# Four stages of a graph network with steps moved between queues, and a softmax with one transfer per table

## The chip, the core and the metric

The kernel runs on one core of one Trainium2 chip. The metric is the device time of one execution, in microseconds (us): 4871.87 us is the median of three runs of the kernel before (4869.02 to 4874.77). The engines are TensorE (PE in the profile, its weight loads PEld), VectorE (DVE), ScalarE (ACT), GpSimd (POOL) and SyncE (SP), which here only issues transfers.

## What is computed

The reference works on a graph of 50,000 nodes with 128 features and 25,000 edges, sorted by their target. All is float32. Four blocks follow one another, each with a residual and a layer norm behind it:

```python
edge_index = jnp.stack([src, dst])
x = _layernorm(x + sage(x, edge_index))           # two convolutions with means over incoming edges, relu between
x = _layernorm(x + attention(x, edge_index))      # 8 heads, own loop for each node, projection, layer norm
x = _layernorm(x + mlp(x, agg(edge_attr_128)))    # 3 layers, layer norm, residual
x = _layernorm(x + rounds(x, edge_attr_26))       # 2 rounds: edge MLP, sum per target, gated update of the nodes
# attention, for each edge and head (h = x @ lin_w.T):
logits = leaky_relu(a_src[src] + a_dst[dst], 0.2)
e = exp(logits - segment_max(logits, dst)[dst]);  alpha = e / segment_sum(e, dst)[dst]
agg = segment_sum(h[src] * alpha, dst)
```

A layer norm takes the mean and the variance over the 128 features of a node, so it needs a sum of squares for each row.

## The kernel before

Nodes lie in 98 groups of 512, edges in 49 groups of 512; a group is four tiles of 128. Because edges are sorted by target, sums over a target's edges are running sums along the edge row that a gate sets back to zero where the target changes (the table `keep_row`, 1 where the edge has the target of the one before, else 0).

The work is cut into ten stages: preparation, `hidden_nodes`, `sage_first`, `sage_second`, `scores`, `softmax`, `attend`, `last_nodes`, and two rounds of `edge_round`. Each is a `Phase` that ends with a barrier over all engines. Inside a stage every engine has its own program, written out by hand: a loop over half-steps `h`. In each half-step an engine goes through its steps in the order in which they are written, and each step belongs to the node group `n = h - lag` or, in every second half-step, to the edge group `k` for which `edge_at(h, lag)` (in `attend`: `at(h, lag)`) gives a number. So the lag says how many half-steps later a step is done, and the place in the loop says what it stands behind on its engine. Between the engines there are semaphores only: `wait_ge` for data, `need` for a buffer that must have been read, `landed` and `reusable` for transfers.

What the change touches, stage by stage:

- `sage_first` (L488). DVE adds a bias to PE's sum (`v`, L697), later makes `v2` (L715); ACT squares `v`, `v2` and a third output `u` (L653 to L664), one operation of 128x512 each; DVE sums the squares of one half-step in one TENSOR_REDUCE of 128x1536 (L693); ACT takes the root (`std`, L642), DVE the reciprocal (L705) and scales. The class `Deviation` (L459) holds these tiles. Its method `sum_squares` (L470 to L478), which the other stages use, lets ACT square four tiles of 128x128 one after the other, each with its row sum (`accum_out`), so that no reduction is needed.
- `sage_second` (L731). For each edge group DVE makes `rows` (L953), the target rows of x; PE turns them (`ps_x`, L119), ACT copies them (`rowsT`, L892), PE multiplies them with the attention vector (L838, again into `ps_x`, one bank for both), and DVE makes `dst_logit` (L912). In PE's loop these two steps stand ahead of the node groups' W1 (L842), `v` (L848), W2 (L853) and W3 (`u`, L858).
- `scores` (L959) makes the logits of all edges and heads, and beside them a gated update of the node groups.
- `softmax` (L1123) lays the 25,088 edges out as 16 chunks x 8 heads on 128 partitions, 1568 columns each: 128x1568, 803 KB a table. It loads four tables (logits, own logits, and the gate row twice, shifted by one) in 16 pieces each from SP and POOL, makes two "bars" from the gates, runs segmented scans over them, and stores two tables in 16 pieces each from SP and ACT.
- `attend` (L1255). At the end of a group DVE multiplies `v3` with the last-edge mark times the reciprocal deviation (`rows`, L1456); SP stores them. ACT's loop holds squares (L477), copies (`x2T`, L1361), roots (L1374) and the relu steps (`hid`, L1378, L1382).
- `last_nodes` (L1468): gates and update of the nodes, a squared value (ACT, L1564) and its row sums (DVE TENSOR_REDUCE, L1583).
- `edge_round` (L1605), first round only: DVE runs a scan that counts the edges of a target (`count`, L1824), right behind the scan of target rows and ahead of the node update.

## Time and profile before

| | us |
|---|---|
| median of 3 runs | 4871.87 (4869.02 to 4874.77) |
| the profiled execution | 4869.6 |
| its span, first to last instruction | 4867.8 |
| mean granted TensorE clock | 0.944 |

| stage | from, us | length, us | PE busy | DVE busy | ACT busy | clock |
|---|---|---|---|---|---|---|
| sage_first | 191.0 | 847.5 | 749.1 | 715.5 | 408.7 | 0.97 |
| sage_second | 1038.5 | 769.9 | 595.9 | 489.5 | 541.1 | 0.89 |
| scores | 1808.4 | 420.6 | 406.1 | 397.6 | 271.7 | 0.98 |
| softmax | 2229.0 | 120.5 | 4.0 | 70.0 | 4.3 | 0.50 |
| attend | 2349.5 | 563.4 | 443.2 | 510.2 | 368.8 | 0.94 |
| last_nodes | 2912.9 | 470.8 | 407.3 | 443.4 | 305.6 | 0.97 |
| edge_round, first | 3383.7 | 732.1 | 679.9 | 515.5 | 252.8 | 0.98 |

Preparation and `hidden_nodes` end at 191.0 us, and the second round fills the rest from 4115.8 us. The stages don't overlap, since each ends with a barrier; within a stage the busy times of the engines overlap.
### The profile page before, as it was taken

To read this page: it belongs to the slowest core of one execution; us is meant where nothing else is said; L and a number is where in the kernel's file an instruction comes from. 1 tells how busy PE (TensorE), PEld (TensorE's weight loads), DVE (VectorE), ACT (ScalarE), POOL (GpSimd) and SP (SyncE) were. 2 spreads that over 40 slices of the span, in tenths; PEclk is the share of its full clock that TensorE was granted. 3 is DMA by queue.
4 is the path that set the end of the run, shared out by engine and by line. 5 is a ranking of instruction groups with operands and counts; after the bars stand their busy time and mean duration, and the time that the engine had idled before them with its cause. 6 is when DMAs were issued, how large, how long until landed. Compare 5 with 4: busy or idle time off the path is not lost. (4 is left out here: it accounts for less than half of the span.)

```text
span 4867.8 us, 64505 instructions
## 1 busy us (share of the span) xinstructions
PE 4141.6 (85%) x17636; PEld 2513.8 (52%) x17636; DVE 3786.7 (78%) x6230; ACT 2449.2 (50%) x7096; POOL 2133.0 (44%) x1949
## 2 busy tenths in 40 slices
PE   7699999967777769992488878887999997999997
PEld 4477777755555545551255545554444443444443
DVE  4488888866666659996799979998777775777775
ACT  3355555547777766662366666664333332333332
POOL 2477777745444437761000002323333331566664
PEclk9899999989888889996799989998999998999998
DMA  8777777756666646662576644554323232434342
GB/s 275 249 222 225 224 225 224 225 157 188 176 175 175 175 131 203 205 205 67 146 202 193 196 137 159 173 172 147 86 77 85 77 84 61 114 109 120 109 120 59
DMA packets 591040, 772.94 MB, mean 159 GB/s; under 512 B 72945, under 2 KB 305026, under 8 KB 590686
## 3 DMA queue, kind: packets, MB, share of 16 engines
q1 hardware_dynamic: 528014, 640.01, 43.1%
q0 software_dynamic: 59040, 125.44, 9.2%
q10 hardware_dynamic: 3632, 3.37, 0.2%
q8 instruction: 149, 2.44, 0.2%
q14 instruction: 205, 1.68, 0.1%
HBM read 498.59 MB, written 275.47 MB: 159 GB/s over the span
## 5 line engine op out<-in xcount | busy, mean ns | idle before, releaser
L141 POOL DMA_INDIRECT round_at_src<-x,map_src x392 | 435.7, 1111 | 476.1 <-PE round_ps_t L119 364.9
L133 POOL DMA_INDIRECT second_at_src<-h,of_src_s x196 | 228.2, 1164 | 373.0 <-PE second_ps_s L119 299.7
L141 POOL DMA_INDIRECT scores_at_src<-x,map_src x196 | 273.8, 1397 | 154.0 <-PE scores_ps_s L119 63.6
L154 POOL MEMSET nodes_minus_half<- 128x4 f32 x1 | 0.1, 102 | 667.0 <-POOLq L38 667.0
L1514 POOL TENSOR_TENSOR nodes_rstd<-nodes_shifted,nodes_minus_half 128x4 f32<-128x4 f32 x98 | 135.7, 1384 | 331.0 <-DVE nodes_shifted L1586 331.0
L1776 ACT ACTIVATE round_hid<-round_ps_hid,cols_s 128x512 f32<-128x512 f32 x196 | 124.1, 684 | 309.6 <-PE round_ps_hid L1729 309.6
L1845 DVE TENSOR_TENSOR_SCAN round_total<-round_keep,round_total,round_hid 128x512 f32<-128x512 f32 x192 | 236.1, 1270 | 49.2 <-ACT round_hid L1776 49.2
L133 POOL DMA_INDIRECT first_at_dst<-in_x,of_dst_s x196 | 223.0, 1138 | 59.9 <-issue 59.9
L148 POOL DMA_INDIRECT h<-first_rows,of_goal_s x196 | 200.7, 1024 | 81.4 <-issue 58.8
L133 POOL DMA_INDIRECT first_at_src<-in_x,of_src_s x196 | 192.5, 982 | 71.0 <-issue 59.4
L148 POOL DMA_INDIRECT out<-round_res,of_goal_s x196 | 197.6, 1008 | 56.9 <-issue 56.6
L936 DVE TENSOR_TENSOR second_out<-second_ps_u,pair 128x1024 f32<-128x1024 f32 x98 | 119.6, 1221 | 110.1 <-PE second_ps_u L858 110.1
L1725 PE MATMUL round_ps_hid<-round_dstT,w_mw 128*128 128x512 f32 x392 | 202.3, 598 | 0.0
L1794 ACT ACTIVATE round_update<-round_update_in,gate_bias 128x512 f32<-128x512 f32 x98 | 70.7, 722 | 259.8 <-DVE round_update_in L1873 259.8
L1726 PE MATMUL round_ps_hid<-round_srcT,w_mw 128*128 128x512 f32 x392 | 200.8, 594 | 0.0
L858 PEld LDWEIGHTS second_ps_u<-w_W_uv,second_hid 128*128 128x128 f32 x784 | 153.0, 195 | 73.3 <-issue 57.8
L858 PE MATMUL second_ps_u<-w_W_uv,second_hid 128*128 128x256 f32 x784 | 186.5, 381 | 0.0
L1321 PE MATMUL attend_ps_w<-w_W_uv,attend_hid 128*128 128x256 f32 x392 | 110.8, 431 | 87.3 <-ACT attend_hid L1378 87.3
L477 ACT ACTIVATE attend_dev_square<-attend_out 128x128 f32<-128x128 f32 x392 | 115.6, 297 | 137.5 <-DVE attend_out L1402 137.5
L693 DVE TENSOR_REDUCE first_dev_var<-first_dev_square 128x12 f32<-128x1536 f32 x104 | 179.6, 1727 | 1.3 <-ACT first_dev_square L664 1.2
L477 ACT ACTIVATE second_dev_square<-second_v 128x128 f32<-128x128 f32 x588 | 174.5, 301 | 4.5 <-DVE second_v L947 1.5
L119 PE MATMUL second_ps_x<-ident,second_rows 128*128 128x128 f32 x196 | 42.6, 356 | 152.6 <-DVE second_rows L953 152.6
(386 smaller groups left out, 12957.1 us busy)
## 6 DMA issues: line engine op xcount, KB each, us to landing
x<-first_x SPq DMA_DIRECT2D x196, 256.0 KB
h<-hidden_h POOLq DMA_DIRECT2D x98, 260.0 KB, 4.6
hidden_xT<-in_xT SPq DMA_DIRECT2D x98, 256.0 KB, 4.6
first_xT<-in_xT SPq DMA_DIRECT2D x98, 256.0 KB, 2.9
second_x<-x SPq DMA_DIRECT2D x98, 256.0 KB, 3.4
x<-second_x SPq DMA_DIRECT2D x98, 256.0 KB
scores_x_in<-x SPq DMA_DIRECT2D x98, 256.0 KB
x<-scores_x SPq DMA_DIRECT2D x98, 256.0 KB, 2.5
```

Source lines behind the costliest of these rows:

```text
L133: pool.indirect_dma_start(out=rows[:, u, :], out_offset=None, in_=table, in_offset=bass.IndirectOffsetOnAxis(ap=index[:, QUAD * n + u:QUAD ...
L141: pool.indirect_dma_start(out=rows[:, u, :], out_offset=None, in_=table, in_offset=bass.IndirectOffsetOnAxis(ap=column(QUAD * n + u), axis ...
L148: pool.indirect_dma_start(out=table, out_offset=bass.IndirectOffsetOnAxis(ap=goal[:, QUAD * n + u:QUAD * n + u + 1], axis=0), in_=rows[:, ...
L477: last = act.activation(self.square[h % self.depth][:, at, :], value[:, j, :], ACT.Square, scale=ROOT, accum_out=self.var[(h + 1) % self.d ...
L693: dve.tensor_reduce(dev.var[h % 2][:, :], dev.square[(h - 1) % 2][:, :, :], mybir.AxisListType.X, ALU.add).then_inc(dev.var_done, 1)
L858: last = pe.matmul(ps_u[:, j, :, :], hid2[n % 2][:, j * P:(j + 1) * P], g.w["W3_uv"][:, :, :], start=True, stop=True)
L936: dve.tensor_tensor(out[n % 2][:, :, :, :].rearrange("p j k d -> p j (k d)"), ps_u[:, :, :, :].rearrange("p j k d -> p j (k d)"), g.pair[: ...
L1514: pool.tensor_tensor(rstd[:, n % 3, :], shifted[:, n % 3, :], minus_half[:, :], ALU.pow).then_inc(rstd_done, 1)
L1725: pe.matmul(ps_hid[m][:, :], w1[:, t, 0, c], dstT[k % 4][:, :], start=True, stop=False)
L1726: pe.matmul(ps_hid[m][:, :], w1[:, t, 1, c], srcT[k % 2][:, :], start=False, stop=False)
L1776: act.activation(hid[k % 2][m][:, :], ps_hid[m][:, :], ACT.Relu, bias=g.col[:, c:c + 1]).then_inc(hid_done, 1)
L1845: dve.tensor_tensor_scan(along(total[k % 2][m]), along(keep[k % 3]), along(hid[k % 2][m]), first, ALU.mult, ALU.add).then_inc(totalled, 1)
```

## The change

Six stages are touched.

- First convolution and node stage: the TENSOR_REDUCE of the squares on DVE goes, and ACT squares tile by tile with a row sum. DVE's steps get the waits on ACT and on its own earlier steps that the reduction had given them.
- Second convolution: PE turns the edge rows and multiplies them with the attention vector behind W2; the turn moves from lag 4 to 5, the product from 5 to 6, ACT's copy from 4 to 5 and to the end of its half-step, DVE's logits from 5 to 7, SP's loads and stores with them; the stage has one half-step more.
- Scores and softmax: a class `Gates` holds the two gate tables and their bars over both stages. SP loads the gate tables early in the scores stage, one transfer each; DVE makes the bars and the least values of the tables in half-steps 20 to 23. Softmax loads two tables and stores two, one transfer each; its bars and its four reductions go.
- Attention: the four tiles of `rows` are scaled copies on ACT, behind its squares; SP stores one half-step later.
- First edge round: the count scan moves to the end of DVE's step, behind the node update; SP's load of the gates waits for it.

Cut to its core (the waits that follow from the moves, and unpacking, left out):

```diff
--- sage_first
@@ scalar
-                    act.wait_ge(s.var_done, h - 1)
+                    need(act, dev.rstd_done, h - 3)
+                    if ok(n := h - 2):
+                        act.wait_ge(dev.squared[0], n + 1)
...
-                    act.activation(dev.tiles(h, 0), v[n % 2][:, :, :], ACT.Square, scale=ROOT).then_inc(dev.squared[0], 1)
+                    dev.sum_squares(act, h, 0, v[n % 2][:, :, :])
...
@@ vector
-                    dve.tensor_reduce(dev.var[h % 2][:, :], dev.square[(h - 1) % 2][:, :, :], mybir.AxisListType.X, ALU.add
-                                      ).then_inc(dev.var_done, 1)
                 if ok(n := h - 1):
                     dve.wait_ge(v_summed, n + 1)
+                    need(dve, x1_done, n - 1)
+                    need(dve, dev.squared[0], n - 1)
--- sage_second
@@ tensor
-                if (k := edge_at(h, 4)) is not None:
-                    pe.wait_ge(rows_done, k + 1)
-                    need(pe, logit_done, k)
-                    turn_tiles(pe, ps_x, rows[k % 2], g.ident).then_inc(rows_turned, 1)
-                if (k := edge_at(h, 5)) is not None:
-                    pe.wait_ge(rowsT_done, k + 1)
-                    pe.matmul(ps_x[:, :], g.att_dst[:, :], rowsT[k % 2][:, :], start=True, stop=True).then_inc(l_summed, 1)
...
                     pe.matmul(ps_2[:, :], g.w["W2"][:, :], hid1[n % 2][:, :], start=True, stop=True).then_inc(summed2, 1)
+                if (k := edge_at(h, 5)) is not None:
+                    pe.wait_ge(rows_done, k + 1)
+                    need(pe, logit_done, k)
+                    turn_tiles(pe, ps_x, rows[k % 2], g.ident).then_inc(rows_turned, 1)
+                if (k := edge_at(h, 6)) is not None:
+                    pe.wait_ge(rowsT_done, k + 1)
+                    pe.matmul(ps_x[:, :], g.att_dst[:, :], rowsT[k % 2][:, :], start=True, stop=True).then_inc(l_summed, 1)
                 if ok(n := h - 3):
@@ scalar
-                if (k := edge_at(h, 4)) is not None:
-                    act.wait_ge(rows_turned, k + 1)
...
                     dev.sum_squares(act, h, 2, v3[n % 2][:, :, :])
+                if (k := edge_at(h, 5)) is not None:
+                    act.wait_ge(rows_turned, k + 1)
+                    need(act, l_summed, k - 1)
+                    reusable(act, rowsT_stored, k)
+                    act.copy(rowsT[k % 2][:, :], ps_x[:, :]).then_inc(rowsT_done, 1)
@@ vector
-                if (k := edge_at(h, 5)) is not None:
+                if (k := edge_at(h, 7)) is not None:
                     landed(dve, goes_here, k)
                     dve.wait_ge(l_summed, k + 1)
--- scores
+                if h == 2:
+                    for tile, shift in ((gates.keep_up, 0), (gates.keep_down, 1)):
+                        row = g.keep_row[:, ds(shift, CHUNKS * gates.wide)].rearrange("o (c w) -> c o w", w=gates.wide)
+                        sp.dma_start(tile[:, :], row.broadcast_to([CHUNKS, HEADS, gates.wide])).then_inc(gates_here, 16)
...
+                if h == 20:
+                    dve.wait_ge(gates_here, 32)
+                    dve.tensor_scalar(gates.bar_up[:, :], gates.keep_up[:, :], 1.0, -LOW, ALU.subtract, ALU.mult)
...
+                if h == 22:
+                    dve.tensor_reduce(gates.least[:, 1, 0:1], gates.keep_up[:, :], mybir.AxisListType.X, ALU.min)
...
--- softmax
-            for c in range(CHUNKS):
-                s = ds(c * wide, wide)
-                sp.dma_start(chunk(score, c), g.logits[0:HEADS, s]).then_inc(logit_here, 16)
-                sp.dma_start(chunk(keep_up, c), g.keep_row[:, s].broadcast_to([HEADS, wide])).then_inc(keep_here, 16)
+            sp.dma_start(score[:, :], by_chunk(g.logits[0:HEADS, :], wide)).then_inc(logit_here, 16)
             sp.wait_ge(weights_done, 1)
-            for c in range(CHUNKS):
-                sp.dma_start(g.alpha[:, ds(c * wide, wide)], chunk(weight, c)).then_inc(stored, 16)
+            sp.dma_start(by_chunk(g.alpha, wide), weight[:, :]).then_inc(stored, 16)
...
+            act.dma_start(own[:, :], by_chunk(g.logits[HEADS:, :], wide)).then_inc(own_here, 16)
...
+            act.dma_start(by_chunk(g.own_alpha, wide), own_weight[:, :]).then_inc(own_stored, 16)
--- attend
@@ scalar
+                if (k := at(h, 9)) is not None:
+                    act.wait_ge(ending_done, k + 1)
+                    reusable(act, stored, k)
+                    for j in range(QUAD):
+                        last = act.activation(rows[k % 2][:, j, :], v3[k % 2][:, j, :], ACT.Copy, scale=ending[k % 2][:, j:j + 1])
+                    last.then_inc(rows_done, 1)
@@ vector
-                    dve.tensor_tensor(rows[k % 2][:, :, :], v3[k % 2][:, :, :], per_node(ending[k % 2][:, :]), ALU.mult).then_inc(rows_done, 1)
--- last_nodes
-                    act.activation(square[n % 3][:, :, :], value[n % 3][:, :, :], ACT.Square, scale=ROOT).then_inc(squared, 1)
+                    for j in range(QUAD):
+                        last = act.activation(square[n % 3][:, j, :], value[n % 3][:, j, :], ACT.Square, scale=ROOT, accum_out=var[:, n % 3, j:j + 1])
...
-                    dve.tensor_reduce(var[:, n % 3, :], square[n % 3][:, :, :], mybir.AxisListType.X, ALU.add).then_inc(var_done, 1)
--- edge_round
+                    if not last_round:
+                        need(sp, counted, n - 2)
...
-                    if not last_round:
-                        need(dve, counted, n)
...
+                if not last_round and ok(n := k + 1):
+                    need(dve, counted, n)
+                    need(dve, cand_in_done, n - 2)
+                    first = end_of(count[(n - 1) % 3]) if n else 0.0
+                    dve.tensor_tensor_scan(along(count[n % 3]), along(keep[n % 3]), g.one[:, 0:1].broadcast_to([P, GROUP]), first,
+                                           ALU.mult, ALU.add).then_inc(counted, 1)
```

## Rows read from the trace of the kernel before

**Rows 1.** Costliest groups of the page: line, operation, count | busy us, mean ns | idle.

```profile
L693 DVE TENSOR_REDUCE first_dev_var<-first_dev_square 128x12 f32<-128x1536 f32 x104 | 179.6, 1727 | 1.3 <-ACT first_dev_square L664 1.2
```

**Rows 2.** Waits 500 to 900 us: us in total, times, longest.

```profile
DVE first_v L697 <- PE first_ps_v L584: 46.3, 25, 1.9
```

**Rows 3.** Timeline (start us, us), then window: length, PE busy, clock, DMA share, GB/s.

```profile
608.52 0.39 PE L584 MATMUL first_ps_v<-centre,first_xT 128*128 128x128 f32 x2
609.00 0.68 DVE L697 TENSOR_TENSOR first_v<-first_ps_v,row 128x512 f32<-128x512 f32 x1
500.00:900.00 400.00, 371.75 (x2657) 1.00 0.73 225
```

**Rows 4.** One line's instructions, 1200 to 1755 us: ns min/median/max, first and last start.

```profile
L953 DVE TENSOR_TENSOR second_rows<-second_v,second_dev_rstd x36: 678/684/685, 1209.9 to 1747.6; 128x512 f32<-128x512 f32 x36
```

**Rows 5.** Timeline of the second convolution; in brackets idle time before, and its releaser.

```profile
1401.64 1.23 DVE L936 TENSOR_TENSOR second_out<-second_ps_u,pair 128x1024 f32<-128x1024 f32 x1 [2.63 <-PE second_ps_u L858]
1403.03 1.14 DVE L947 SCALAR_TENSOR_TENSOR second_v<-second_out,second_dev_rstd,second_extra 128x128 f32<-128x128 f32 x4
1404.69 0.67 DVE L912 SCALAR_TENSOR_TENSOR second_dst_logit<-second_goes_on,second_ps_x 16x512 f32<-16x512 f32 x1
1410.43 1.11 PE L119 MATMUL second_ps_x<-ident,second_rows 128*128 128x128 f32 x4 [3.11 <-DVE second_rows L953]
1415.73 0.58 ACT L892 COPY second_rowsT<-second_ps_x 128x512 f32<-128x512 f32 x1
```

**Rows 6.** The same stage, PE, first and last of five early groups.

```profile
1093.81 0.66 PE L119 MATMUL second_ps_x<-ident,second_rows 128*128 128x128 f32 x4 [3.11 <-DVE second_rows L953]
1149.11 0.66 PE L119 MATMUL second_ps_x<-ident,second_rows 128*128 128x128 f32 x4 [3.11 <-DVE second_rows L953]
```

**Rows 7.** Windows: length, PE, PEld, DVE, ACT, POOL busy us, clock, DMA share, GB/s.

```profile
37.70:191.00 153.30, 135.22 (x590) 72.50 (x590) 74.80 (x197) 68.61 (x99) 53.37 (x98) 0.97 0.95 339
2000.00:2200.00 200.00, 200.00 (x829) 113.48 (x828) 197.50 (x293) 134.74 (x220) 135.96 (x95) 1.00 0.66 205
2228.00:2262.00 34.00, 0.00 (x0) 0.00 (x0) 0.23 (x2) 1.28 (x1) 16.47 (x32) 0.50 0.46 95
```

**Rows 8.** Timeline of softmax and of the attention stage's first load and use.

```profile
2261.82 0.98 DVE L1225 TENSOR_SCALAR soft_bar_up<-soft_keep_up 128x1568 f32<-128x1568 f32 x1 [32.71 <-DMA soft_keep_down<-keep_row]
2274.16 1.78 DVE L1201 TENSOR_REDUCE soft_ends<-soft_bar_up 128x1 f32<-128x1568 f32 x1
2337.36 8.77 ACTq L1173 DMA_DIRECT2D own_alpha<-soft_own_weight  x16
2349.52 0.35 SPq L1297 DMA_DIRECT2D attend_srcT<-x_srcT  x1
2352.23 2.07 PE L1328 MATMUL attend_ps_a<-attend_srcT,w_linT 128*128 128x512 f32 x2 [41.28 <-DMA attend_srcT<-x_srcT]
```

**Rows 9.** Timeline of the attention stage.

```profile
2703.08 1.99 PE L1321 MATMUL attend_ps_w<-w_W_uv,attend_hid 128*128 128x256 f32 x8 [1.04 <-ACT attend_hid L1378]
2706.63 1.89 PE L1321 MATMUL attend_ps_u<-w_proj_uv,attend_meanT 128*128 128x256 f32 x8
2709.55 1.22 DVE L1402 TENSOR_TENSOR attend_out<-attend_ps_u,pair 128x1024 f32<-128x1024 f32 x1
2713.56 3.57 PE L1321 MATMUL attend_ps_w<-w_W_uv,attend_hid 128*128 128x256 f32 x8 [2.03 <-ACT attend_hid L1378]
2724.74 1.99 PE L1321 MATMUL attend_ps_w<-w_W_uv,attend_hid 128*128 128x256 f32 x8 [1.04 <-ACT attend_hid L1378]
```

**Rows 10.** Timeline of the first edge round, ACT's scaled copies.

```profile
3509.76 1.14 ACT L1786 ACTIVATE round_res<-round_ps_t,valid_first 128x128 f32<-128x128 f32 x4
```

**Rows 11.** Waits 3100 to 3350 us.

```profile
PE nodes_ps_v L119 <- ACT nodes_vT L1560: 26.8, 55, 0.5
```

**Rows 12.** Waits 3450 to 4050 us, and the count scan among the groups there.

```profile
PE round_ps_t L126 <- DVE round_newT L1838: 26.3, 42, 0.6
L1824 DVE TENSOR_TENSOR_SCAN round_count<-round_keep,round_count,eps 128x512 f32<-128x512 f32 x41 | 52.4, 1279 | 0.0
```

More of the change, by code:

```diff
@@ L629, in _ @@
         def _(act):
+            act.wait_ge(dev.cleared, 2)
             for h in range(halves):
@@ L759, in sage_second @@
         block = ph.block()
-        halves = of + 7
+        halves = of + 8
         def ok(n):
@@ L956, in _, with __init__, sb, by_chunk @@
                     dve.tensor_tensor(x3[n % 2][:, :, :], v3[n % 2][:, :, :], per_node(dev.scale(h, 2)), ALU.mult).then_inc(x3_done, 1)
-def scores(nc, g, d):
+class Gates:
+    def __init__(self, nc, stack, wide):
+        def sb(name, shape):
+            return stack.enter_context(nc.sbuf_tensor(f"gates_{name}", list(shape), F32))
+        self.wide = wide
+        self.keep_up, self.keep_down, self.bar_up, self.bar_down = (sb(n, [P, wide]) for n in ("keep_up", "keep_down", "bar_up", "bar_down"))
+        self.least = sb("least", [P, 2, 2])
+def by_chunk(rows, wide):
+    return rows.rearrange("h (c w) -> c h w", w=wide)
+def scores(nc, g, d, gates):
     of, edges, t = g.groups, g.quads, 0
@@ L1120, in _, with softmax @@
                     dve.tensor_tensor(newT[n % 3][:, :], part[n % 3][:, :], cand[n % 3][:, :], ALU.add).then_inc(newT_done, 1)
-def softmax(nc, g, d):
+def softmax(nc, g, d, gates):
     wide = g.tiles * P // CHUNKS
@@ L1129, in softmax @@
     with Phase(nc, "soft") as ph:
-        (keep_up, keep_down, bar_up, bar_down, score, own, up, down, peak, weight, own_weight, total) = (ph.sb(n, [P, wide]) for n in (
-            "keep_up", "keep_down", "bar_up", "bar_down", "score", "own", "up", "down", "peak", "weight", "own_weight", "total"))
-        ends = ph.sb("ends", [P, 4])
+        score, own, up, down, peak, weight, own_weight, total = (ph.sb(n, [P, wide]) for n in (
+            "score", "own", "up", "down", "peak", "weight", "own_weight", "total"))
+        keep_up, keep_down, bar_up, bar_down = gates.keep_up, gates.keep_down, gates.bar_up, gates.bar_down
+        ends = ph.sb("ends", [P, 2])
         row, after = ph.sb("row", [1, 4, HEADS, CHUNKS]), ph.sb("after", [1, 2, HEADS, CHUNKS])
@@ L1179, in _ @@
                 for m in range(4):
-                    last = pe.transpose(ps_row[0:1, m * P:(m + 1) * P], ends[:, m:m + 1], g.ident[:, :])
+                    value = ends[:, m:m + 1] if m < 2 else gates.least[:, k, m - 2:m - 1]
+                    last = pe.transpose(ps_row[0:1, m * P:(m + 1) * P], value, g.ident[:, :])
                 last.then_inc(row_done, 1)
@@ L1195, in chain, with exchange @@
                 dve.wait_ge(step, done[0])
[L1197 removed]
+            def exchange(k, up_last, down_last, mix, join, empty):
                 dve.tensor_copy(ends[:, 0:1], up_last)
[L1200 to L1202 removed]
+                chain(dve.tensor_copy(ends[:, 1:2], down_last))
                 dve.sem_inc(scanned, 1)
@@ L1819, in _ @@
                     dve.tensor_tensor_scan(along(dstT[n % 4]), along(keep[n % 3]), along(ps_t[0]), first, ALU.mult, ALU.add).then_inc(dstT_done, 1)
-                    if not last_round:
-                        need(dve, counted, n)
-                        need(dve, cand_in_done, n - 2)
-                        first = end_of(count[(n - 1) % 3]) if n else 0.0
-                        dve.tensor_tensor_scan(along(count[n % 3]), along(keep[n % 3]), g.one[:, 0:1].broadcast_to([P, GROUP]), first,
-                                               ALU.mult, ALU.add).then_inc(counted, 1)
                 if last_round and ok(n := k - 3):
@@ L1937, in build @@
         sage_second(nc, g, d)
-        scores(nc, g, d)
-        softmax(nc, g, d)
+        with ExitStack() as shared:
+            gates = Gates(nc, shared, edges // CHUNKS)
+            scores(nc, g, d, gates)
+            softmax(nc, g, d, gates)
         attend(nc, g, d)
```

83 lines of the change are left out of this document (33 added, 50 removed).

## The prediction

> **What bounds the kernel now.** I read the stage windows first, then the waits inside each stage, then the timeline of one period, because the ten stages are closed by barriers and the share of busy time over the whole span says nothing of any one of them. A stage repeats one pattern 49 times (an edge group, two half-steps), so the question for each is which loop of waits closes the period. The reader should look for three things: whether the engine from which work is taken waits for somebody else (then nothing is gained), whether a wait comes back once per period (then it is worth itself times 49), and whether the start and the end of a stage are a chain (then every removed microsecond counts).
>
> **First convolution** (sums of squares from DVE to ACT). The removed reduction takes 1.73 us [rows 1], twice per edge group. In one half of the group it lies in front of a wait of 1.85 us for PE's sum v, seen 25 times in 400 us, once per group of 16.2 us [rows 2]: taking it away lengthens that wait and nothing else. In the other half DVE starts on v at 609.00, and PE's last piece of v ends at 608.52+0.39 = 608.91 [rows 3]: only 0.09 us can be gained there. So the period is held by PE's v, then DVE, then PE again. ACT takes over the sums in pieces, 12 of 128x128 for 3 whole ones per half; its next use (the deviation) came late only because it waited for the reduction, so there is room. I expect no gain per group. What does gain is the drain, where the last two or three halves are a chain reduction, root, reciprocal: 2 x 1.73, about **-4 us**. Bounds: -55 if the loop lets DVE's time through (below), +20 if ACT, now fuller, delays the rows that PE waits for by 0.4 us per group.
>
> **Second convolution** (edge rows turned behind W2 instead of at the head of the half). The period is 15.36 us ((1747.6-1209.9)/35 [rows 4]). PE sits idle 3.11 us each time for DVE's rows, then does the transposes, W1, v, W2 and u, and DVE's next output waits for that [rows 5]. While PE stood at full clock, the same loop took (1149.11-1093.81)/4 = 13.83 us [rows 6], and the four transposes 0.66 us against 1.11 us in the later one [rows 5, 6]: 1.53 us per group are the lower of the two clock levels behind that wait. After the change I follow the loop from an even output at T=0, with the distances of [rows 5]: its v3 starts at 1.39, the logits of the edges at 3.05 and end at 3.72. PE may now turn the rows (the single bank is free when DVE has read the logits) at 3.80, then u, 1.89 us as the same form takes in [rows 9], ending at 6.13; the odd output at 6.17; its v3 from 7.57 to 8.70; ACT's four squares to 9.93; ACT's copy of the turned rows, 0.58 us [rows 5], to 10.51; PE's attention product at 10.6 and u to 13.35; the next even output at 13.38. So 13.38 against 15.36 at full clock. Two waits of 1.8 and 1.1 us stand for the one of 3.1. Part of the low clock will stay: in the attention stage a PE wait of 2.03 us was followed by slow products in 5 of 18 periods, of which one stands [rows 9], and 0.27 of 1.53 is 0.4. That leaves -1.58 per group, x 49 = -77, and one more half-step in the drain, some 3 us, on the other side; a little is lost in the first groups, already at 13.83: **-72 us** by this count; with fewer slow stretches -91. I take **-80**. The new waits are the price: PE now waits on ACT's copy with the W2 of the next half queued behind it, and ACT's copy stands behind its squares. If that made the loop as long as 15.05 the gain would be 15 (rival D).
>
> **Scores** (gates added to DVE). PE is busy 200.00 of 200 us and DVE 197.50 [rows 7], so DVE has little slack and what it gets is paid once DVE's lead is used up. Added: two operations like the bar of 0.98 us and two reductions of 1.78 us [rows 8], which overlap a little, and a small one: 5.4 us. PE never waits in that stretch, so DVE runs ahead by something that hides a part; I estimate 1.5 us. Cost **+4**, bounds +1 (spread over four half-steps, all hidden but the reductions' rest) and +10 (nothing hidden, and 1.6 MB of extra loads delaying the stage's start by 4.7 us at the 339 GB/s of [rows 7]).
>
> **Softmax** (one transfer per table). Today DVE starts 32.71 us into the stage [rows 8], after 64 pieces issued by two queues; only 95 GB/s flow then, at a DMA share of 0.46 [rows 7]. Two tables of 803 KB are left instead of four. At the share's full value the same packets would give 206 GB/s, 7.8 us; at the 339 GB/s of the hidden stage 4.7. A first load of 256 KB was issued at 2349.52 and used at 2352.23 [rows 8], which puts the latency at 2.7-0.75 = 1.95. So 6.6 to 9.7; I take 8.5, a gain of 24.3. The two bars, 1.9 us, go to the scores; four reductions, 1.7 each, go too, 6.8. The stores: today 16 pieces issued from 2337.36 for 8.77 us, and the next stage's first load at 2349.52, 12.2 us later [rows 8]; one store needs 1.95 + 2.4 and the same end, 6 to 9: I take -5. Sum **-38**, bounds -41 and, at today's bytes per second and today's stores (32.71 x 1/2), -25.
>
> **Attention** (rows from DVE to ACT). DVE, the bound of the plain 10.48 us period (2703.08 to 2713.56 [rows 9]), loses 0.7 us. But ACT's four scaled copies, 1.14 us for four of the same form [rows 10], of which 1.05 until the next starts, come between its squares and its copy of x2T. From the output at 2709.55 to PE's w product at 2713.56 there are 4.01 us, and from w to the end of u (2703.08 to 2706.63+1.89) 5.44 [rows 9]: 4.01 + 1.05 + 5.44 + 0.03 = 10.53. ACT takes DVE's place as the bound and nothing is won: +0.05 x 48 = 2. The w product behind a wait of 2.03 us sometimes takes 3.57 instead of 1.99; the period then was 11.18 (2713.56 to 2724.74 [rows 9]), 0.70 more, because DVE hid the rest. Without DVE's cover all 1.58 count: 0.88 x 0.27 x 48 = 11. **+10**, bounds -34 (DVE's 0.7 come through) and +40. The Trainium skill, "ScalarE: Activation LUTs", section What ACT_TABLE_LOAD costs, gives 186 ns + 0.833 per element and about 93 more for a pointer operand, less 93 of overlap; by that, as an estimate, four copies hold ACT 1.17 us, 0.12 more per group than I count, and the sum would be some 6 us later.
>
> **Node stage** (one more reduction from DVE to ACT). PE waits 0.49 us for ACT's vT in each of 55 half-steps [rows 11]; ACT in turn waits for PE's gates. DVE is not in that loop, so its reduction of 0.7 us is free; ACT's pieces fall where it waited. **-1**, bounds -10 and +5.
>
> **First edge round** (count scan behind the update). PE waits for DVE's newT 42 times, 26.3 us, 0.63 each [rows 12]. The count scan, 1.28 us, stood ahead of newT and now stands behind everything; newT comes 1.28 earlier, more than the wait. What then decides is PE's own work; the scan delays the next group's candidate by 0.15, not waited for. 0.65 x 48 = **-31**, bounds -36 and -15 (half returns as a wait for the next turn).
>
> **Sum** against the profiled run of 4869.6 us: -4 -80 +4 -38 +10 -1 -31 = -140, so 4729.6. That run lies 2.3 under the median, 4871.9, and so the forecast is **4732**.
>
> **The rivals.** *B, the DVE time that is taken away was the bound after all:* the first stage then falls to PE's busy time, 371.75 of 400 us [rows 3], that is 16.2 x 0.07 x 49 = -55 in place of -4; the node stage loses PE's waits, 0.49 x 98 = -48 in place of -1; attention takes -34 in place of +10: 4732-51-47-44 = 4590. For it: DVE is the fullest engine of those stages. Against it: the 1.85 and 0.49 us waits. The Trainium skill, "VectorE: DVE Perf Modes", section Rules for kernel authors, calls a tensor_reduce on the hot path the slowest DVE operation and advises restructuring; here its 1.73 us lie under a wait of 1.85 [rows 1, 2], so the trace bears the price out and not the gain. *D, the second convolution's wait only changes its name:* PE waits for logits or for ACT's copy and the group falls to 15.05, -15 in place of -80: 4797. For it: the squares, the copy and the product stand in series there, and any slip counts in full. Against it: each has its measured length in the 13.38. *E, the single transfers move no more bytes per second, nor do the stores end sooner:* softmax gains 9 to 25 in place of 38, in the middle 17: 4753. For it: today's 95 GB/s at half a DMA share. Against it: the pieces, not the engines, limit it, since the share is 0.46. *C, slower:* the new, shorter waits of PE each bring the lower clock level in every period: attention then pays 1.58 a group on a loop without cover, 10.53+1.58 = 12.11 against 0.73 x 10.48 + 0.27 x 11.18 = 10.67, +70, and the second stage pays 1.34 at the rows and 1.6 at u, 13.38+2.9 = 16.3, +47: -4+47+4-38+70-1-31 = +47, 4919. It decides from the point where the two stages together lose over 69 us.
>
> **How the numbers follow.** Forecast 0.72, D 0.12, B 0.07, E 0.05, C 0.04. The bounds of the single costs, added as independent, give some 45 us to either side of 4732, more on the low side because B can come in part; D's 4797 is included. Range **4650 to 4800**; B and C, 0.11, and some of the forecast's tails lie outside. A change of over 0.2%, about 10 us, is what a measurement of this kernel tells from none: faster **0.94**, within **0.02**, slower **0.04**.
>
> **What would show it.** Right: windows of 690 us for the second convolution, 83 for softmax, 700 for the first edge round, 847 unchanged for the first, 471 for the nodes, 570 for attention; PE's waits on rows of 3.11 us gone, and new ones on ACT's copy of 1 us; DVE's wait for v in the first stage grown by about 1.7. Wrong: a first or node stage shorter by 30 us or more (B), an attention period under 10.3, a second stage still near 15 us, or DVE starting softmax 16 us in.

## The result and the profile after

The changed kernel takes 4745.71 us (median of four executions, 4739.89 to 4745.97) against 4873.32 us for the kernel before on the same chip: a ratio of 0.9735, 95% interval 0.9718 to 0.9752. Forecast were 4732 us and a range of 4650 to 4800. The profiled execution of the changed kernel took 4739.9 us, with a span of 4738.1 us against 4867.8 us, 129.7 us less.

Because each stage ends with a barrier, the spans split without a rest. Here are the windows of the changed kernel by stage; the columns are the window, its length, then busy us (count) of PE, PEld, DVE, ACT and POOL, the granted clock, the DMA share and GB/s:

```profile
200.21:1029.07 828.86, 745.75 (x5292) 624.70 (x5292) 545.67 (x1086) 571.23 (x2849) 612.75 (x588) 0.98 0.69 215
1029.07:1726.93 697.86, 542.00 (x2450) 362.86 (x2450) 494.90 (x988) 530.94 (x2511) 331.59 (x294) 0.97 0.66 190
1726.93:2149.45 422.52, 406.28 (x1666) 229.63 (x1666) 401.17 (x593) 270.36 (x442) 253.33 (x196) 0.98 0.63 199
2149.45:2232.29 82.84, 4.04 (x16) 2.53 (x16) 61.37 (x41) 4.30 (x3) 0.00 (x0) 0.50 0.15 39
2232.29:2818.75 586.46, 444.06 (x1470) 270.65 (x1470) 483.18 (x990) 425.97 (x2124) 0.00 (x0) 0.93 0.59 176
2818.75:3287.28 468.53, 406.21 (x1764) 232.73 (x1764) 385.11 (x686) 347.40 (x1177) 135.36 (x99) 0.98 0.49 166
3287.28:3987.18 699.90, 675.68 (x2058) 314.70 (x2058) 511.41 (x592) 247.37 (x490) 234.05 (x198) 0.98 0.29 82
```

| stage | before, us | after, us | change | forecast |
|---|---|---|---|---|
| first convolution, from its first load | 837.9 | 828.9 | -9.0 | -4 |
| second convolution | 769.9 | 697.9 | -72.0 | -80 |
| scores | 420.6 | 422.5 | +1.9 | +4 |
| softmax | 120.5 | 82.8 | -37.7 | -38 |
| attention | 563.4 | 586.5 | +23.1 | +10 |
| node stage | 470.8 | 468.5 | -2.3 | -1 |
| first edge round | 732.1 | 699.9 | -32.2 | -31 |
| stages not touched | 952.6 | 951.1 | -1.5 | 0 |

Three stages carry the gain (second convolution, softmax, first edge round), and attention gives some of it back. DVE lost 170 us of work in the first convolution alone (715.5 to 545.7) and the stage became 9 us shorter: the busy time of an engine says little.

**First convolution.** The waits between 500 and 900 us, as in [rows 2] (us in total, times, longest):

```profile
DVE first_v L696 <- PE first_ps_v L584: 125.2, 50, 3.5
PE first_ps_t L119 <- DVE first_x L709: 18.8, 25, 0.8
PE first_ps_g L576 <- DVE first_v L716: 9.5, 25, 0.4
```

DVE now waits 125.2 us for PE's v where it waited 46.3 [rows 2]: 79 us over 24.7 groups, 3.2 us of the 3.46 us that the two reductions took. PE's own two waits for DVE, once per group each, are what they were before:

```profile
PE first_ps_t L119 <- DVE first_x L710: 18.8, 25, 0.8
PE first_ps_g L576 <- DVE first_v L715: 9.5, 25, 0.4
```

The removed work became waiting.

**Second convolution.** One edge group on the timeline, as in [rows 5]:

```profile
1399.28 1.23 DVE L937 TENSOR_TENSOR second_out<-second_ps_u,pair 128x1024 f32<-128x1024 f32 x1 [2.92 <-PE second_ps_u L859]
1402.33 0.67 DVE L913 SCALAR_TENSOR_TENSOR second_dst_logit<-second_goes_on,second_ps_x 16x512 f32<-16x512 f32 x1
1403.15 0.63 PE L119 MATMUL second_ps_x<-ident,second_rows 128*128 128x128 f32 x4 [1.75 <-DVE second_dst_logit L913]
1405.54 1.23 DVE L937 TENSOR_TENSOR second_out<-second_ps_u,pair 128x1024 f32<-128x1024 f32 x1 [0.57 <-PE second_ps_u L859]
1409.32 0.56 ACT L902 COPY second_rowsT<-second_ps_x 128x512 f32<-128x512 f32 x1
1409.94 1.12 PE L854 MATMUL second_ps_x<-second_rowsT,att_dst_s 128*128 128x512 f32 x2 [0.95 <-ACT second_rowsT L902]
1412.83 1.22 DVE L937 TENSOR_TENSOR second_out<-second_ps_u,pair 128x1024 f32<-128x1024 f32 x1 [2.92 <-PE second_ps_u L859]
```

PE's one wait of 3.11 us [rows 5] is now two, 1.75 us for DVE's logits and 0.95 us for ACT's copy; from output to output it is 13.55 us. The four transposes take 0.63 us, as at full clock in [rows 6], and the stage's granted clock is 0.97 where it was 0.89.

**Softmax**, as in [rows 8]:

```profile
2149.45 0.54 SPq L1181 DMA_DIRECT2D soft_score<-logits  x1
2158.75 1.79 DVE L1246 SCALAR_TENSOR_TENSOR soft_weight<-soft_score 128x1568 f32<-128x1568 f32 x1 [9.18 <-DMA soft_own<-logits]
2225.62 0.56 ACTq L1195 DMA_DIRECT2D own_alpha<-soft_own_weight  x1
2232.29 0.33 SPq L1314 DMA_DIRECT2D attend_srcT<-x_srcT  x1
```

DVE starts 9.3 us into the stage, not 32.8, and from the last store to the next stage it is 6.7 us, not 12.2.

**Attention**, as in [rows 9]: ACT's four copies with what follows them, and PE's product w three times:

```profile
2660.58 1.26 ACT L1416 ACTIVATE attend_rows<-attend_v,attend_ending 128x128 f32<-128x128 f32 x4
2661.75 0.56 ACT L1378 COPY attend_x2T<-attend_ps_t 128x512 f32<-128x512 f32 x1
2695.32 1.99 PE L1338 MATMUL attend_ps_w<-w_W_uv,attend_hid 128*128 128x256 f32 x8 [2.21 <-ACT attend_hid L1395]
2705.98 2.80 PE L1338 MATMUL attend_ps_w<-w_W_uv,attend_hid 128*128 128x256 f32 x8 [2.21 <-ACT attend_hid L1395]
2718.34 1.99 PE L1338 MATMUL attend_ps_w<-w_W_uv,attend_hid 128*128 128x256 f32 x8 [2.21 <-ACT attend_hid L1395]
```

The plain period is 10.66 us (2695.32 to 2705.98; 10.48 before), the one with slow products 12.36 (2705.98 to 2718.34; 11.18 before). 11 of the 48 periods are of the long kind. In the long one above, the granted clock of the stretch behind the wait is 0.68, so part of it ran at the lower level. Here are the windows of the product w in the plain period (from 2695.32) and in the long one (from 2705.98), with the columns of the stage windows above:

```profile
2695.30:2698.20 2.90, 2.88 (x11) 2.20 (x12) 2.90 (x10) 2.06 (x15) 0.00 (x0) 1.00 0.96 300
2705.98:2708.80 2.82, 2.82 (x9) 2.36 (x10) 2.82 (x9) 2.00 (x14) 0.00 (x0) 0.68 0.97 309
```

### The profile page after: what moved, and what is told of

Read it like the earlier page. It is cut to its first block and busy times, and to the rows that moved or that the text cites. A ratio compares the mean times of both kernels' runs of the same rounds, so it can differ in the third digit from the quotient of the medians.

```text
span 4738.1 us, 67250 instructions
## 1 busy us (share of the span) xinstructions
PE 4079.8 (86%) x17636; PEld 2462.9 (52%) x17636; DVE 3527.0 (74%) x5979; ACT 2693.8 (57%) x10038; POOL 2073.2 (44%) x1917
## 5 line engine op out<-in xcount | busy, mean ns | idle before, releaser
L477 ACT ACTIVATE first_dev_square<-first_v 128x128 f32<-128x128 f32 x784 | 232.6, 297 | 204.3 <-DVE first_v L696 138.8
L133 POOL DMA_INDIRECT second_at_src<-h,of_src_s x196 | 206.2, 1052 | 317.0 <-DVE map_src L922 247.8
L141 POOL DMA_INDIRECT scores_at_src<-x,map_src x196 | 253.3, 1292 | 178.4 <-PE scores_ps_s L119 85.8
L696 DVE TENSOR_TENSOR first_v<-first_ps_v,row 128x512 f32<-128x512 f32 x98 | 67.8, 692 | 257.0 <-PE first_ps_v L584 257.0
L133 POOL DMA_INDIRECT first_at_src<-in_x,of_src_s x196 | 193.1, 985 | 71.5 <-issue 59.4
L477 ACT ACTIVATE second_dev_square<-second_out 128x128 f32<-128x128 f32 x392 | 116.2, 297 | 137.9 <-DVE second_out L937 137.9
```

Source lines behind the costliest of these rows:

```text
L133: pool.indirect_dma_start(out=rows[:, u, :], out_offset=None, in_=table, in_offset=bass.IndirectOffsetOnAxis(ap=index[:, QUAD * n + u:QUAD ...
L141: pool.indirect_dma_start(out=rows[:, u, :], out_offset=None, in_=table, in_offset=bass.IndirectOffsetOnAxis(ap=column(QUAD * n + u), axis ...
L477: last = act.activation(self.square[h % self.depth][:, at, :], value[:, j, :], ACT.Square, scale=ROOT, accum_out=self.var[(h + 1) % self.d ...
```

## The experiments

The theory behind the forecast: a stage's period is a loop of waits, and only what stands on that loop counts, wherever the work lies. Its rivals: the load of DVE or ACT itself is the bound (B), and in the second convolution the wait only changes its name (D). In attention a further question came up: is it ACT's copies that cost the 23 us, or their place, or the clock? The runs below were made on other chips than the result; the kernel before took 4872.7 to 4878.7 us there, so medians of different runs compare to some 5 us. The ratios are each to the kernel before on the run's own chip, and the stage lengths come from one profiled execution each.

### Attention: the part undone, moved, and PE given more to do

Undone, with DVE's rows as in the kernel before:

> The changed kernel with the attention stage as it was before (rows multiplied by DVE); everything else stays changed. Theory (ACT's four copies of 1.26 us stand between its squares and PE's next product, so ACT closes the loop at 10.67 us instead of DVE at 10.48, and every slow product counts in full, 12.36 against 11.18): the stage returns from 586 us to about 563, the kernel from 4746 to about 4722, the period to 10.48 and 11.18. Rival (the 23 us come from something outside the attention part, such as the clock or the loads as the stage before leaves them): stage still 575 to 586, kernel within 10 us of 4746.

Measured: 4720.77 us, ratio to before 0.9691 (0.9675 to 0.9707), the stage 560.6 us.

```profile
2673.41 1.99 PE L1338 MATMUL attend_ps_w<-w_W_uv,attend_hid 128*128 128x256 f32 x8 [2.03 <-ACT attend_hid L1395]
2683.89 2.43 PE L1338 MATMUL attend_ps_w<-w_W_uv,attend_hid 128*128 128x256 f32 x8 [2.04 <-ACT attend_hid L1395]
2695.08 2.00 PE L1338 MATMUL attend_ps_w<-w_W_uv,attend_hid 128*128 128x256 f32 x8 [1.04 <-ACT attend_hid L1395]
```

The periods are 10.48 and 11.19 us again: the loss belongs to this part of the change, and without it the kernel is 25 us faster.

The same copies on the same engine, ahead of the squares of the output instead of behind them:

```diff
                 if (k := at(h, 7)) is not None:
                     act.wait_ge(out3_done, k + 1)
                     dev.sum_squares(act, h, 1, out3[k % 2][:, :, 0, :])
+                if (k := at(h, 9)) is not None:
+                    act.wait_ge(ending_done, k + 1)
...
+                        last = act.activation(rows[k % 2][:, j, :], v3[k % 2][:, j, :], ACT.Copy, scale=ending[k % 2][:, j:j + 1])
+                    last.then_inc(rows_done, 1)
                 if (k := at(h, 1)) is not None:
```

> The changed kernel, but ACT's four scaled copies stand ahead of its squares of the output, in the 1.12 us that ACT waits there, instead of behind them. ACT and DVE have the same work as in the changed kernel. Theory (it is the place on ACT that costs, not the load): the copies leave the loop, which falls to about 9.6; DVE, 0.7 us less than before, bounds at 9.8; the stage is 530 to 550 us, the kernel about 4705. Rival (ACT's load, or PE's clock, sets the period wherever the copies stand): period 10.5 or more, kernel 4735 to 4750.

Measured: 4686.34 us, ratio 0.9621 (0.9605 to 0.9637), the stage 526.4 us.

```profile
2649.94 1.99 PE L1338 MATMUL attend_ps_w<-w_W_uv,attend_hid 128*128 128x256 f32 x8 [1.41 <-ACT attend_hid L1395]
...
2655.42 1.22 DVE L1425 TENSOR_TENSOR attend_out<-attend_ps_u,pair 128x1024 f32<-128x1024 f32 x1
2655.76 1.26 ACT L1407 ACTIVATE attend_rows<-attend_v,attend_ending 128x128 f32<-128x128 f32 x4
...
2659.68 1.99 PE L1338 MATMUL attend_ps_w<-w_W_uv,attend_hid 128*128 128x256 f32 x8 [1.28 <-ACT attend_hid L1395]
2669.54 1.99 PE L1338 MATMUL attend_ps_w<-w_W_uv,attend_hid 128*128 128x256 f32 x8 [1.41 <-ACT attend_hid L1395]
```

The copies now lie beside DVE's output, which ACT waits for anyway. The period is 9.8 us and DVE bounds: it is busy 477 of 526 us, and between 2400 and 2700 us it waits 0.3 us in all. So ACT's load is not the price; the place is. PE's waits are shorter, 1.3 to 1.4 us, and no slow products are left in this stretch. 60 us lay between two places on one queue, the clock that comes back included.

The part of the clock by itself: PE makes one product twice (the target rows by linT), ahead of its wait, with the same result:

```diff
+                    pe.matmul(ps_b[:, :], g.w["linT"][:, :], dstT[k % 3][:, :], start=True, stop=True)
                     pe.matmul(ps_b[:, :], g.w["linT"][:, :], dstT[k % 3][:, :], start=True, stop=True).then_inc(b_summed, 1)
```

> The changed kernel, but in the attention stage PE makes one product (the target rows times linT) twice, 49 times 0.86 us of work more, with the same result; it lies ahead of the wait of 2.21 us for ACT. Theory (the loop is ACT's, 10.67 us, and the periods of 12.36 us, 11 of 47, come from the lower clock behind that long wait): the wait shrinks to about 1.35 us, the granted clock stays at the upper level, the periods of 12.36 go, the stage falls from 586 us by 11 x 1.69 = 19 to about 567, the kernel to about 4727, with more work done. Rival 1 (the slow periods have another cause and the wait is harmless): stage 586 as now. Rival 2 (the added product delays the transposes and so ACT's copy): stage 600 or more.

Measured: 4732.18 us, ratio 0.9703 (0.9686 to 0.9721), the stage 569.0 us.

```profile
2646.11 1.99 PE L1338 MATMUL attend_ps_w<-w_W_uv,attend_hid 128*128 128x256 f32 x8 [1.35 <-ACT attend_hid L1396]
2656.78 1.99 PE L1338 MATMUL attend_ps_w<-w_W_uv,attend_hid 128*128 128x256 f32 x8 [1.35 <-ACT attend_hid L1396]
```

PE works 469 us instead of 444 and the stage is 17.5 us shorter. 45 of the 48 periods are 10.7 us long and none 12.4; the granted clock of the stage is 0.96, not 0.93. So of the loss of 23 us, ACT's place in the loop makes the period 10.66, and the lower clock behind PE's wait of 2.21 us, no longer covered by DVE, makes most of the rest; some 4 us lie in the first and last groups.

### Second convolution: are the two new waits links of the loop?

ACT's copy of the turned rows behind the second relu, no longer at the end of its half-step:

```diff
                     act.activation(hid2[n % 2][:, :], ps_2[:, :], ACT.Relu, bias=g.col[:, 2:3]).then_inc(hid2_done, 1)
+                if (k := edge_at(h, 5)) is not None:
+                    act.wait_ge(rows_turned, k + 1)
...
+                    act.copy(rowsT[k % 2][:, :], ps_x[:, :]).then_inc(rowsT_done, 1)
                 if (k := edge_at(h, 2)) is not None:
                     act.wait_ge(v_done, k + 1)
                     dev.sum_squares(act, h, 1, v[k % 2][:, :, :])
```

> The changed kernel, but in the second convolution ACT copies the turned rows right behind the second relu, where it then waits 1.67 us for DVE, and not behind its squares at the end of the half-step. Theory (the new loop of 13.55 us runs through ACT's squares and the copy, and PE waits 0.95 us for it each group): that wait goes, about 1.1 us a group, the stage falls from 698 to about 645, the kernel to about 4693. Rival (the loop is held by PE's and DVE's own work, the wait only shows where the slack lies): the wait moves to another product and the stage stays within 10 us of 698.

Measured: 4684.7 us, ratio 0.9621 (0.9604 to 0.9637), the stage 640.1 us, 57.8 us less. PE's waits between 1300 and 1600 us:

```profile
PE second_ps_x L119 <- DVE second_dst_logit L913: 44.5, 24, 3.6
```

The wait for the copy is gone and the period is 12.3 us. The wait was a link of the loop.

DVE's logits as well, half a step earlier, ahead of the output for which DVE waits (`edge_at(h, 6)` in place of 7, and SP's load and store one half-step earlier):

> The changed kernel with ACT's copy of the turned rows behind the second relu (as in second_rowsT_early, stage 640 us, period 12.3) and also DVE's edge logits half a step earlier, ahead of its output, where it waits 2.7 us for PE. Theory (the second of the two new waits, 1.85 us of PE for the logits, is a link of the loop as the first was): that wait goes, the period falls to 10.8 to 11.3, where PE's and ACT's own work of some 10.8 us end it; stage 565 to 590, kernel about 4630. Rival (with one wait gone PE's work bounds, the wait is slack): stage 630 to 645, kernel within 10 us of 4685.

Measured: 4650.1 us, ratio 0.9536 (0.9519 to 0.9553), the stage 604.6 us, the period 11.8 us. PE's waits between 1200 and 1550 us:

```profile
PE second_ps_t L119 <- ACT second_x2T L869: 35.1, 30, 2.4
```

The rivals of both runs fall, but the expected 10.8 to 11.3 us (a stage of 565 to 590) were too low: PE now waits 1.2 us per group for ACT's copy x2T. Here rival D's picture is right in small: the two waits of 1.75 and 0.95 us are gone, and a new one of 1.2 stands in their place. ACT is busy 527.5 of 604.6 us.

### First convolution: load or order

DVE's reciprocal and x1 ahead of its wait for v, no longer behind it; no work is added or taken away:

```diff
+                if 1 < h:
+                    dve.wait_ge(dev.std_done, h - 1)
+                    dve.reciprocal(dev.rstd[h % 2][:, :], dev.std[h % 2][:, :]).then_inc(dev.rstd_done, 1)
+                    dve.wait_ge(dev.rstd_done, h - 1)
+                if ok(n := h - 2):
...
+                    dve.tensor_tensor(x1[n % 2][:, :, :], v[n % 2][:, :, :], per_node(dev.scale(h, 0)), ALU.mult).then_inc(x1_done, 1)
                 if ok(n := h - 1):
                     dve.wait_ge(v_summed, n + 1)
```

> The changed kernel, but in the first convolution DVE takes the reciprocal and scales x1 before it waits for PE's sum v, instead of behind v. DVE's load is the same. Theory (the stage is held by a loop in which PE waits 0.75 and 0.38 us a group for DVE, which itself waited 3.5 and 1.5 us for PE's v; order decides, not DVE's load): PE's waits go, the period falls from 16.16 towards 15.05, the stage from 829 to about 780, the kernel to about 4697. Rival (GpSimd's twelve gathers and scatters of about 1.05 us with 0.3 us between them hold the period, PE's waits are slack): period 16.1 to 16.2 and kernel within 10 us of 4746.

Measured: 4735.68 us (4724.57 to 4743.48), ratio 0.9726 (0.9709 to 0.9742), the stage 808.3 us instead of 828.9. The waits between 300 and 1000 us:

```profile
DVE first_x L699 <- DMA x<-first_x: 41.1, 30, 2.7
ACT first_rows L664 <- DMA h<-first_rows,of_goal_s: 40.4, 17, 4.6
PE first_ps_g L576 <- DVE first_v L716: 25.2, 46, 1.0
```

Neither theory came out whole. PE's wait for x1 is gone, and 32 of 46 periods are 15.3 us long, near the 15.05 expected. The others reach up to 19.7. The eight of 16.6 us and more are those in which ACT waits over 3 us for the scatter of rows into `h` to land; DVE's waits for its stores of x lengthen a period only from 2.4 us on, and those of up to 1.9 us stand in periods of 15.3 as well. What holds the 15.3 no run took apart. The stage's window is 20 us shorter, where 170 us of removed DVE work gave 9. But that window is of the fastest of four executions, and in the median the gain is 10 us, with an interval that overlaps that of the changed kernel (0.9718 to 0.9752). That the stage gained is seen from the other profiles: where it stands as in the changed kernel, in seven of them, it takes 825.4 to 830.5 us; with the new order 808.3 here and 816.9 in the last run below.

### Softmax: pieces, bytes, or the shape of a piece

The kernel before with one transfer per table, four in, two out; GpSimd's loads are issued by ACT, and the rest of the stage is unchanged:

> The kernel before, but softmax loads its four tables in one transfer each (two by SP, two by ACT) and stores two in one each; the gate tables, bars and reductions stay in the stage. It parts what the pieces cost from what the bytes cost. If the number of pieces and the queue of GpSimd set the 32.7 us: four tables of 803 KB at the rate of the changed kernel (two tables, 9.3 us after the stage's start, 1.9 of them latency) need about 17 us, the stores 6.7 in place of 12.2, the stage 99 us in place of 120.5. If the bytes set it: DVE still starts at 30 to 33 us, stage 115.

Measured: 4846.78 us, ratio 0.9936 (0.9914 to 0.9957), the stage 95.7 us.

```profile
2229.24 0.64 SPq L1150 DMA_DIRECT2D soft_keep_up<-keep_row  x1
2244.60 1.79 DVE L1222 SCALAR_TENSOR_TENSOR soft_weight<-soft_score 128x1568 f32<-128x1568 f32 x1 [2.40 <-DMA soft_own<-logits]
```

With all the bytes of before the four tables are there after 15.4 us. The transfers alone (fewer pieces, and none from GpSimd) give 24.8 us of the 37.7; the gates loaded and worked out earlier give the other 12.9, at a price of 1.9 in the scores stage.

Why pieces are slow: the changed kernel with each table in 4 transfers of 4 chunks:

```diff
-            sp.dma_start(score[:, :], by_chunk(g.logits[0:HEADS, :], wide)).then_inc(logit_here, 16)
+            for q in range(4):
+                c = slice(q * 4 * HEADS, (q + 1) * 4 * HEADS)
+                sp.dma_start(score[c, :], by_chunk(g.logits[0:HEADS, ds(q * 4 * wide, 4 * wide)], wide)).then_inc(logit_here, 16)
```

> The changed kernel, but softmax loads each of its two tables in 4 transfers of 4 chunks (32 partitions) and not in one of 16 chunks (128 partitions); the bytes and the length of a run, 6272 bytes, are the same. In the kernel before, with pieces of 8 rows, the DMA share stood at 0.5 for all of the 32 us; with one transfer it stands at 0.9. Theory 1 (the number of transfers costs: 64 in the kernel before, 2 in the changed one): 8 transfers cost next to nothing more, DVE starts 9 to 11 us after the stage's start. Theory 2 (a transfer uses as many of the 16 DMA engines as its outermost dimension has entries, 8 in the pieces of before, 16 in the single ones, 4 here): the share falls to 0.25 to 0.3 and DVE starts 25 us or more after the stage's start, the kernel is 15 us longer, about 4761.

Measured: 4753.49 us, ratio 0.9758 (0.9729 to 0.9786), the stage 91.8 us, DVE's start 18.3 us in. The view of the transfers gives the busy share of the 16 DMA engines in 40 slices, in tenths; here the loads of this kernel, of the changed one and of the kernel before:

```profile
DMA  0005012222222212222222222222222222122200
...
DMA packets 288, 1.61 MB, mean 87 GB/s; under 512 B 32, under 2 KB 32, under 8 KB 288
```

```profile
DMA  0000079499899989898989999999889999000000
...
DMA packets 288, 1.61 MB, mean 171 GB/s; under 512 B 32, under 2 KB 32, under 8 KB 288
```

```profile
DMA  0455554545554545555445555544455554547200
...
DMA packets 1536, 3.22 MB, mean 98 GB/s; under 512 B 1024, under 2 KB 1024, under 8 KB 1536
```

The stretches are 2153.0 to 2171.5, 2149.4 to 2158.8 and 2229.0 to 2261.8 us. With 4 entries in the outermost dimension the load keeps about a quarter of the engines busy, with 8 half, with 16 nine tenths, for the same runs of 6272 bytes. Which engines ran is not in the trace; their share is, and the packets under 512 B agree with it: 32 in 8 transfers and 32 in 2, so 4 and 16 to a transfer, as many as the entries.

Eight transfers are not many, and the load took twice as long, so theory 1 falls. Theory 2 holds for the share and not for the time: DVE started after 18.3 us and not 25, since the bytes per second did not follow the share. In the steady part this kernel moved some 108 GB/s with a quarter of the engines, and the kernel before no more with half of them (98 on the mean). As an estimate from the mean share of the 16 engines over these stretches (0.22, 0.48 and 0.73), their length and the 256, 512 and 256 packets of 6272 bytes, a packet held its engine for 0.25 us here, 0.49 us in the kernel before and 0.43 us in the changed one. So from the kernel before to the changed one it is nearly twice the engines at nearly the same time of a packet, but the share alone doesn't set the rate. Why a packet took 0.49 us in the kernel before and 0.25 here, and what the 64 pieces and GpSimd's queue have to do with it, no run shows.

### All four reorderings

> The changed kernel with all four reorderings at once: ACT's scaled copies ahead of its squares in attention (stage 526 alone), ACT's copy and DVE's logits early in the second convolution, DVE's x1 ahead of v in the first (stage 808 alone). If the stages are independent, as the barriers between them say, the gains add: 4746 - 60 - 21 and what second_both_early gains (110 to 130 by theory): about 4545. If a stage leaves its successor something to pay (loads, clock), less by more than 15 us.

Measured: 4576.83 us (4574.91 to 4585.6), ratio 0.9386 (0.9368 to 0.9405): faster than both kernels. The windows of the first and second convolution and of attention:

```profile
202.10:1019.00 816.90, 740.08 (x5292) 623.83 (x5292) 548.19 (x1086) 560.41 (x2849) 609.79 (x588) 0.98 0.71 218
1019.00:1619.10 600.10, 524.71 (x2450) 363.14 (x2450) 532.56 (x988) 527.51 (x2511) 352.57 (x294) 0.98 0.78 221
2125.00:2653.50 528.50, 424.31 (x1470) 260.95 (x1470) 477.20 (x990) 419.70 (x2124) 0.00 (x0) 0.97 0.65 195
```

The gains add: alone the three parts gave 10.0, 95.6 and 59.4 us in the median, 165.0 in sum, and together 168.9. By the windows it is 828.9 - 816.9 = 12.0, 97.8 and 58.0, 167.8 in sum; the two spans differ by 162.0, as the other stages took 5.8 us longer in this execution. The 4545 expected counted 110 to 130 us for the second convolution, more than its own run gave, and 21 for the first, which kept 12 of its 20.

## Why the forecast came out, step by step

- **First convolution, -4 against -9.0.** The step that the reductions lie under waits held: the period fell by 0.04 us, of 0.09 allowed. The mis-sized term is the drain, the end of the stage where no new group starts. From the last v to the end of the stage it was 1038.5 - 1006.2 = 32.3 us and is 1029.1 - 1002.4 = 26.7: 5.6 us, the time of three reductions rather than two; the rest is the period and the first groups. The line's instructions with first and last start, of before and of after:

```profile
L697 DVE TENSOR_TENSOR first_v<-first_ps_v,row x98: 676/691/692, 219.8 to 1006.2; 128x512 f32<-128x512 f32 x98
```

```profile
L696 DVE TENSOR_TENSOR first_v<-first_ps_v,row x98: 691/692/692, 219.5 to 1002.4; 128x512 f32<-128x512 f32 x98
```

- **Second convolution, -80 against -72.0.** The loop was counted link by link at 13.38 us and is 13.55: the logits start where they were put, 3.05 us after the output, then each hand-over from one engine to the next cost a few hundredths more (x at 3.87 for 3.80, the product l at 10.66 for 10.6) and the product l took 0.1 us longer. The low clock was over-counted: of 48 periods two are long (14.3 and 15.4), 0.05 us per group for my 0.4. The mean before was lower than the 15.36 I used, 15.18, since five groups ran at 13.8. 48 x (15.18 - 13.60) = 76, and the two ends of the stage, with the half-step added, took 4 back. The count itself gave -72; what missed was choosing -80 between it and the -91 of an undisturbed clock. That the count met the measured -72.0 is luck in part: its period after, 13.38 + 0.4, was 0.18 us too long, as was its period before, and the two cancel.
- **Scores, +4 against +1.9.** By the difference 3.5 of the 5.4 us were hidden, where I estimated 1.5. This was the one size without a row.
- **Softmax, -38 against -37.7.** Load -23.5 for -24.3, stores -5.5 for -5, bars and reductions as counted. The load's size came from scaling the bytes per second with the share, which takes a packet's time as fixed. Between the kernel before and the changed one that nearly held (0.49 and 0.43 us by the estimate above); with 4 entries it did not (0.25). So the size was right partly by luck. And the share of 0.46 [rows 7] need not be a sign that issuing limits, as I took it: a steady half is what 8 entries in the outermost dimension give.
- **Attention, +10 against +23.1.** The mechanism held (ACT takes DVE's place, slow products count in full) and each term was too small. The copies hold ACT for 1.17 us (2660.58 to 2661.75), not 1.05: the plain period is 10.66 and not 10.53, 34 periods make 0.18 x 34 = 6 where I had 2. A slow stretch costs 12.36 - 10.66 = 1.70 in place of 1.58, and the long periods went from 11.18 to 12.36, 1.18 x 11 = 13 where I had 11. The remaining 4 us are in the first and last groups, for which I had no term. The price of the copies came from a row [rows 10] whose input lies in PSUM, while v3 lies in SBUF. The Trainium skill, "ScalarE: Activation LUTs", section What ACT_TABLE_LOAD costs, gives 1.17 us as an estimate from its figures, and the measured 1.17 us agree with the page.
- **Node stage, -1 against -2.3, and first edge round, -31 against -32.2.** The loops were read rightly. In the edge round PE's wait for newT is gone and PE is busy 675.7 of 699.9 us. No run undid these two parts alone.
- **The rivals.** B fell: DVE's removed time was waiting time in the first convolution and the node stage, and in attention it came through only when ACT's copies were moved. D came as a change of names (logits and copy), at 2.7 us in place of 3.11, but the loop was still 1.6 us shorter. C fell: only 11 of 48 attention periods were slow and nearly none of the second convolution's. E fell: the two single loads moved 171 GB/s on the mean against 98 in the kernel before, and the stores ended 5.5 us sooner.

The errors are -5, +8, -2, 0, +13, -1, -1 and -1.5 us. Some cancel; the sum is missed by 10 us in the profiled run and by 14 in the median, and attention alone is 13.

## What to carry to other kernels

In a stage with fixed queues, find the loop of waits and count it link by link before moving work: work taken from an engine that waits becomes waiting, and work put on an idle engine costs all of its time if it stands between two links, and next to nothing if it stands where that engine waits (60 us between two places on ACT here). After each link is taken away look for the next wait, since it is often another engine a little behind. Look at the outermost dimension of a transfer: loads with 16 entries in it moved about twice the bytes per second of those with 4 or 8 here.

## What the hardware showed that I had not expected

- The share of DMA engines that a load keeps busy follows the entries of its outermost dimension: 0.2 to 0.25 with 4, 0.5 with 8, 0.9 with 16, for the same runs of 6272 bytes. The bytes per second do not follow it in the same way: 87, 98 and 171 GB/s on the mean of the three stretches. The Trainium skill, "DMA: Bandwidth & Descriptors", section Why a DMA increments its semaphore by 16 and not by 1, says that a transfer is spread over the largest number of engines up to 16 that divides the slowest dimensions of both sides; the three shares agree with it.
- More work on PE made the kernel faster: 49 products made twice, 25 us of PE time, gave 13 us in the median and 17.5 in the stage's window. The granted clock of the stage rose from 0.93 to 0.96, and the plain period stayed at 10.66 us.
- ACT's squares of 128x128 take 0.29 us with their input in SBUF (`first_v`) and 0.26 us with it in PSUM (`first_ps_u`), in the same stage of the changed kernel; one row of each stands below. No run tested this alone.

```profile
611.04 0.26 ACT L477 ACTIVATE first_dev_square<-first_ps_u 128x128 f32<-128x128 f32 x1
...
616.85 0.29 ACT L477 ACTIVATE first_dev_square<-first_v 128x128 f32<-128x128 f32 x1
```
